# A two-layer transformer kernel on one core: the weights' stage split in two, and the expert stage's TensorE order and row tables rearranged

### Which function is being tuned?

```python
mod = (silu(c) @ wmod).reshape(4, 6, 1, -1)           # per layer: shifts, scales, gates
ga = (2 * (ga >= 0) - 1) * jnp.maximum(jnp.abs(ga), 0.25)   # gb the same
h = layernorm(x) * (1 + ca) + sa
x = x + ga * attention(h)
h = layernorm(x) * (1 + cb) + sb
x = x + gb * ffn(h)
# ffn of layer 1, the expert stage:
xn = batchnorm(x2) * gamma + beta
q = (xn @ w_q.T).reshape(b, n, 2, h, kd).transpose(2, 0, 1, 3, 4)
sim = einsum('pbnhd,hkpd->pbnhk', q, keys)            # 2 sides, 8 heads, 32 keys
s, i = top_k(sim, 8)                                  # on both sides, then of the 64 sums
scores, pk = top_k(all_scores, 8)
idx = take_along_axis(i_x * 32 + i_y, pk)
o = gelu(einsum('bnd,bnhkd->bnhk', inputs, key_in[idx])) * softmax(scores)
out = einsum('bnhk,bnhkd->bnd', o, key_out[idx])
```

### What does the change do?

The weights' stage keeps the loads and products that the first steps of the attention stage need: the small weights, wmod of layer 0, the layer 1 projections, the first batch of X. The expert weights (keys, key_in, w_q, key_out), the other batches of X, the second layer's modulation, the gates' bounds and the similarity product w_sim move into the attention stage, to the cycle in which the first operands are loaded; their work is on TensorE, ScalarE and GpSimd there, and their tiles lie in the memory of `probs`. The stores of the second projection chunk beyond the first head group are issued behind the first load. In the expert stage the sums of a chunk run in a row, followed by the turned picks, the output and then the dots of w+1 with the similarities of w+3 (two buffers of `sim`); all 16 groups of hot_a are made on VectorE (`near_rows` is gone); half of find_top moves ahead of the tables.

```diff
-                sp.dma_start(c8[0:B, :], d["L0_c"]).then_inc(small, 16)
-                sp.dma_start(c8[B:2 * B, :], d["L1_c"]).then_inc(small, 16)
                 sp.dma_start(wuq[:, :], d["L0_attn_W_uq"]).then_inc(small, 16)
                 sp.dma_start(wo[:, :], d["L0_attn_W_o"]).then_inc(small, 16)
+                sp.dma_start(wdq[:, :], d["L0_attn_W_dq"]).then_inc(small, 16)
+                sp.dma_start(wuv[:, :], d["L0_attn_W_uv"]).then_inc(small, 16)
+                sp.dma_start(wuk[:, :], d["L0_attn_W_uk"]).then_inc(small, 16)
+                sp.dma_start(wdkv[:, :], d["L0_attn_W_dkv"]).then_inc(small, 16)
                 sp.dma_start(brow[:, :], d["L0_ffn_bias"].rearrange("(a c) -> a c", a=1)).then_inc(small, 16)
-                sp.dma_start(wdq[:, :], d["L0_attn_W_dq"]).then_inc(small, 16)
-                sp.dma_start(wdkv[:, :], d["L0_attn_W_dkv"]).then_inc(small, 16)
-                sp.dma_start(wuk[:, :], d["L0_attn_W_uk"]).then_inc(small, 16)
-                sp.dma_start(wuv[:, :], d["L0_attn_W_uv"]).then_inc(small, 16)
-                for j, name in enumerate(("wq", "wk", "wv", "wo")):
-                    sp.dma_start(w1[:, j, :], d[f"L1_attn_{name}"]).then_inc(small, 16)
-                for b in range(B):
-                    sp.dma_start(k.X[:, b * TB:(b + 1) * TB, :],
-                                 d["L0_attn_x"][b].rearrange("(n p) c -> p n c", p=P)).then_inc(loaded, 16)
-                sp.wait_ge(rows_ready, 1)
-                sp.dma_start(k.rows.rearrange("l b j c -> b l j c"), rows[:, :, :, :]).then_inc(rows_out, 16)
-                sp.wait_ge(rows_out, 16)
-
-                sp.dma_start(k.mod_t[:, :, :, :], bcast(k.rows[0], 0, P)).then_inc(k.mod_in, 16)
-                sp.dma_start(k.gate_y[:, :, :], bcast(k.rows[1, :, 0, :], 0, P)).then_inc(k.mod_in, 16)
-                sp.dma_start(k.gate[:, :, :], bcast(k.rows[1, :, 3, :], 0, P)).then_inc(k.mod_in, 16)
+                sp.dma_start(k.X[:, 0:TB, :], d["L0_attn_x"][0].rearrange("(n p) c -> p n c", p=P)).then_inc(k.x_in[0], 16)
 
             @block.scalar
             def _(act):
-                for layer in range(2):
-                    act.dma_start(wmod[:, layer, :], d[f"L{layer}_wmod"]).then_inc(loaded, 16)
-                for side in range(2):
-                    for g in range(2):
-                        act.dma_start(keys[:, g, side, :],
-                                      d["L1_ffn_keys"][4 * g:4 * g + 4, :, side, :]
-                                      .rearrange("h k d -> (h k) d")).then_inc(loaded, 16)
-                act.dma_start(kin[:, :, :], d["L1_ffn_key_in"].rearrange("(a b) c -> a b c", b=EB)).then_inc(loaded, 16)
-                for half in range(2):
-                    act.dma_start(k.key_out[half * EA:(half + 1) * EA, :, :],
-                                  d["L1_ffn_key_out"].rearrange("(a b) c -> a b c", b=EB)).then_inc(loaded, 16)
-                act.dma_start(wq[:, :, :], d["L1_ffn_w_q"].rearrange("(s p) c -> p s c", p=P)).then_inc(loaded, 16)
-                act.dma_start(k.w_f0[:, :], d["L0_ffn_weight"]).then_inc(loaded, 16)
-                act.dma_start(k.bn_w[:, 0:1], d["L1_ffn_gamma"].rearrange("(c a) -> c a", a=1)).then_inc(loaded, 16)
-                act.dma_start(k.bn_w[:, 1:2], d["L1_ffn_beta"].rearrange("(c a) -> c a", a=1)).then_inc(loaded, 16)
+                act.dma_start(c8[0:B, :], d["L0_c"]).then_inc(small, 16)
+                act.dma_start(c8[B:2 * B, :], d["L1_c"]).then_inc(small, 16)
+                act.dma_start(k.wmod[:, 0, :], d["L0_wmod"]).then_inc(k.wmod_in[0], 16)
+                for j, name in enumerate(("wq", "wk", "wv", "wo")):
+                    act.dma_start(w1[:, j, :], d[f"L1_attn_{name}"]).then_inc(w1_in, 16)
+                act.dma_start(k.wmod[:, 1, :], d["L1_wmod"]).then_inc(k.wmod_in[1], 16)
...
                 pe.wait_ge(taken, 1)
                 nc.tensor.matmul(pb[6][:, 0:C], wdq[:, :], wuq_t[:, :], start=True, stop=True)
                 nc.tensor.matmul(pb[6][:, C:2 * C], wuq_t[:, :], wdq[:, :], start=True, stop=True)
@@ -234,26 +203,17 @@
                 pe.wait_ge(taken, 2)
                 nc.tensor.matmul(pb[7][0:L, 0:C], wuk[:, :], aq_t[:, :], start=True, stop=True)
                 nc.tensor.matmul(pb[7][:, 2 * C:3 * C], wdkv[:, :], veff[:, :], start=True, stop=True).then_inc(turned, 1)
+                pe.wait_ge(k.wmod_in[0], 16)
                 pe.wait_ge(taken, 3)
-                nc.tensor.matmul(pb[7][:, C:2 * C], wdkv[:, :], keff_t[:, :], start=True, stop=True).then_inc(turned, 1)
-
+                for j in range(6):
+                    last = nc.tensor.matmul(pb[3][:, j * B:(j + 1) * B], k.wmod[:, 0, j * C:(j + 1) * C],
+                                            sil[:, 3, 0:B], start=True, stop=True)
+                last.then_inc(turned, 1)
                 pe.wait_ge(taken, 4)
-                for layer in range(2):
-                    for j in range(6):
-                        at = (6 * layer + j) * B
-                        last = nc.tensor.matmul(pb[0][:, at:at + B], wmod[:, layer, j * C:(j + 1) * C],
-                                                sil[:, 3, layer * B:(layer + 1) * B], start=True, stop=True)
-
-                for layer in range(2):
-                    last = nc.tensor.matmul(pb[1 + layer][0:B, :], sil[:, 3, layer * B:(layer + 1) * B],
-                                            wmod[:, layer, 2 * C:6 * C], start=True, stop=True)
-                last.then_inc(turned, 1)
-                pe.wait_ge(taken, 5)
-                for s in range(2 * HS):
-                    side, h = s // HS, s % HS
-                    last = nc.tensor.matmul(pb[7][:, s * NK:(s + 1) * NK], wq[:, s, :],
-                                            keys_t[:, 2 * (h // 4) + side, (h % 4) * NK:(h % 4 + 1) * NK],
-                                            start=True, stop=True)
+                nc.tensor.matmul(pb[5][:, 0:C], wdkv[:, :], keff_t[:, :], start=True, stop=True).then_inc(turned, 1)
+                pe.wait_ge(w1_in, 4 * 16)
+                for j in range(4):
+                    last = nc.tensor.transpose(pb[2][:, j * P:(j + 1) * P], w1[:, j, :], k.ident[:, :])
...
+                def load_experts():
+                    for side in range(2):
+                        for g in range(2):
+                            sp.dma_start(k.keys[:, g, side, :],
+                                         d["L1_ffn_keys"][4 * g:4 * g + 4, :, side, :]
+                                         .rearrange("h k d -> (h k) d")).then_inc(k.big_in, 16)
+                    sp.dma_start(k.kin, d["L1_ffn_key_in"].rearrange("(a b) c -> a b c", b=EB)).then_inc(k.big_in, 16)
+                    sp.dma_start(k.wq, d["L1_ffn_w_q"].rearrange("(s p) c -> p s c", p=P)).then_inc(k.big_in, 16)
+                    for half in range(2):
+                        sp.dma_start(k.key_out[half * EA:(half + 1) * EA, :, :],
+                                     d["L1_ffn_key_out"].rearrange("(a b) c -> a b c", b=EB)).then_inc(k.big_in, 16)
...
+
+                def load_x(b):
+                    sp.dma_start(k.X[:, b * TB:(b + 1) * TB, :],
+                                 d["L0_attn_x"][b].rearrange("(n p) c -> p n c", p=P)).then_inc(k.x_in[b], 16)
+
+                def spread_rows():
+                    sp.wait_ge(rows_ready, 1)
+                    sp.dma_start(k.rows.rearrange("l b j c -> b l j c"), k.rows_sb[:, :, :, :]).then_inc(rows_out, 16)
+                    sp.wait_ge(rows_out, 16)
+                    sp.dma_start(k.mod_t[:, :, :, :], bcast(k.rows[0], 0, P)).then_inc(k.mod_in, 16)
+                    sp.dma_start(k.gate_y[:, :, :], bcast(k.rows[1, :, 0, :], 0, P)).then_inc(k.mod_in, 16)
+                    sp.dma_start(k.gate[:, :, :], bcast(k.rows[1, :, 3, :], 0, P)).then_inc(k.mod_in, 16)
...
-                sp.dma_start(trig[:, :, :], d["trig"]).then_inc(trig_in, 16)
+                load_experts()
+                load_x(1)
                 for cycle in range(FIRST, LAST):
                     for s, u, step in project_steps(cycle):
                         for w in range(2):
-                            if step == s_low(s, w):
+                            if step == s_low(s, w) and s:
                                 store_part(s, u, w)
+                            if step == s_low(s, w) and not s:
+                                store_first(u, w)
+                                if u + 1 < CHUNKS:
+                                    store_others(u, w)
                     if cycle == -LEAD:
                         load(0, (0,))
-                        for quad in range(1, OPS):
-                            load(quad, (0, 1))
+                        for w in range(2):
+                            store_others(CHUNKS - 1, w)
+                        load(1, (0, 1))
+                        spread_rows()
+                        load(2, (0, 1))
+                        for b in range(2, B):
```

(184 more changed lines are left out.)

102 lines of the change are left out of this document (53 added, 49 removed).

### What did one profiled run look like?

The page is one execution under the profiler, slowest core; times in us unless marked ns, Lnnn a source line. Parts: engine busy times, 40 slices in busy tenths (PEclk is TensorE's granted clock), DMA queues, the critical chain, the costliest instruction groups (busy, mean ns, idle before and its releaser), DMA issues. The chain is left out here.

```text
span 1802.6 us, 46015 instructions
## 1 busy us (share of the span) xinstructions
PE 1366.1 (76%) x18566; PEld 664.4 (37%) x18566; DVE 1292.1 (72%) x4238; ACT 996.3 (55%) x1708; POOL 491.4 (27%) x923
## 2 busy tenths in 40 slices
PE   3437898888888888888999899997517666767565
PEld 2212333333333323333333333332215455545555
DVE  1147787787787778688777777760896987899881
ACT  0204767666766766666766776666343444435440
POOL 0401433543543454444442342323100000000000
PEclk9657999999999999999999999999657777767776
DMA  5430411410410221220131131100000000000000
GB/s 139 129 114 1 144 44 39 143 33 28 139 49 28 80 82 53 81 80 28 37 130 48 34 130 51 49 8 1 1 1 4 9 9 3 9 9 9 4 10 14
DMA packets 76450, 90.22 MB, mean 50 GB/s; under 512 B 9150, under 2 KB 56583, under 8 KB 75791
## 3 DMA queue, kind: packets, MB, share of 16 engines
q1 hardware_dynamic: 70586, 82.17, 14.0%
q10 hardware_dynamic: 5652, 5.11, 1.1%
HBM read 46.62 MB, written 39.86 MB: 48 GB/s over the span
## 5 line engine op out<-in xcount | busy, mean ns | idle before, releaser
L1104 ACT ACTIVATE probs<-psum 128x512 f32<-128x512 f32 x1152 | 621.9, 596 | 305.6 <-PE psum L1334 302.9
L945 DVE TENSOR_REDUCE neg_two<-psum 128x2 f32<-128x1024 f32 (+3 forms) x480 | 495.5, 1078 | 167.9 <-PE psum L1291 167.2
L1334 PE MATMUL psum<-qop,kop 112*128 112x512 bf16 (+7 forms) x1536 | 360.0, 335 | 13.2 <-ACT probs L1104 12.8
L869 POOL TENSOR_SCALAR_AFFINE_SELECT probs<-probs 128x256 f32<-128x256 f32 (+1 forms) x640 | 230.4, 367 | 382.1 <-ACT probs L1104 368.1
L1354 PE MATMUL psum<-probs,vop 128*32 128x512 f32 (+3 forms) x3072 | 316.9, 508 | 4.1 <-ACT out_sb L1111 3.5
L945 DVE TENSOR_REDUCE neg_max<-psum 128x2 f32<-128x768 f32 (+3 forms) x224 | 194.0, 914 | 107.2 <-PE psum L1291 106.5
L2006 PE MATMUL psum<-x_wts,x_hot_a 64*64 64x16 f16 x8192 | 111.0, 193 | 170.7 <-issue 147.2
L1291 PE MATMUL psum<-kop,qop 48*128 48x512 bf16 (+3 forms) x1536 | 184.7, 341 | 39.4 <-DVE Y L987 17.6
L1334 PEld LDWEIGHTS psum<-qop,kop 112*128 112x128 bf16 (+1 forms) x1536 | 108.9, 98 | 241.8 <-ACT probs L1104 160.7
L1279 PE MATMUL psum<-mask_a,ident 128*128 128x128 bf16 x1024 | 107.2, 226 | 106.4 <-DVE neg_two L945 42.3
L2006 PEld LDWEIGHTS psum<-x_wts,x_hot_a 64*64 64x64 f16 x8192 | 105.3, 142 | 179.3 <-issue 177.2
(11 more groups left out here) (222 smaller groups left out, 1718.6 us busy)
## 6 DMA issues: line engine op xcount, KB each, us to landing
q_products<-p_parts SPq DMA_DIRECT2D x28, 384.0 KB, 3.4
k_products<-p_parts SPq DMA_DIRECT2D x28, 384.0 KB, 3.8
qop<-q_products SPq DMA_DIRECT2D x64, 144.0 KB
kop<-k_products SPq DMA_DIRECT2D x62, 144.0 KB
qop<-q_products SPq DMA_DIRECT2D x64, 96.0 KB
kop<-k_products SPq DMA_DIRECT2D x62, 96.0 KB
q_products<-p_parts SPq DMA_DIRECT2D x14, 256.0 KB, 3.8
k_products<-p_parts SPq DMA_DIRECT2D x14, 256.0 KB, 3.9
```

What stands on the lines that cost most here:

```text
L869: nc.gpsimd.affine_select(out=block_of, in_=block_of, compare_op=ALU.is_ge, fill=0.0, base=0, pattern=[[0, block_of.shape[1]], [1, P]], ch ...
L945: ins = nc.vector.tensor_reduce(dst, ring_pair(job)[:, :, at:at + len(pairs) * w] .rearrange("p b (i k) -> p b i k", k=w), AX.X, ALU.max, ...
L1104: nc.scalar.activation(probs[:, n % PBUF, :], score[n % SCORES], ACT.Exp, scale=float(DH) ** -0.5).then_inc(exped, 1)
L1334: last = nc.tensor.matmul(score[n % SCORES][:, at:at + wide], kop[quad % OPS][rows, place(h), key * P:(key + 1) * P], qop[quad % OPS][rows ...
```

### How long did it take before?

| what | value |
|---|---|
| median of three executions | 1802.74 us |
| profiled execution, time / span | 1804.3 us / 1802.6 us |
| busy, share of the span: PE / DVE / ACT / POOL | 76% / 72% / 55% / 27% |
| weights' stage, 0 to 55 us: busy PE / DVE / ACT | 24.0 / 11.7 / 1.9 us |
| expert stage, 1465 to 1525 us (one chunk): busy PE / DVE / ACT | 39.6 / 50.7 / 26.0 us, granted clock 0.70 |
| in that chunk, ScalarE's work on the rows of hot_a (L1757, L1762) | 6.3 + 10.8 us (the second straddles the edge: 5.4 us each) |
| in that chunk, VectorE's groups of hot_a (L1904) | 10 in 3.4 us |
| in that chunk, dots (L1967) and similarities (L1958) on PE | 8.8 + 5.4 us |

### What did the forecast say?

The prediction took TensorE's serial row, 56.5 us a chunk, to bound the expert stage, with VectorE at about 54. Gains of 29 us at the start and 16 in the expert stage gave 1758 us, range 1736 to 1778.

### What happened to the run time?

Change in run time: -4.7%.

The kernel took 1717.87 us (four executions, 1717.07 to 1720.66) against 1804.39 us before in the same comparison: ratio 0.9526, 95% interval 0.9503 to 0.9548, 86.5 us less. The range given ended at 1736 us; the gain is nearly twice the forecast.

A forecast was written before the change was run, and what follows sets the result against it.

The forecast's parts named there:

- the sum: Whole kernel: 29 us gained at the start and 16 us counted in the expert stage, giving 1758 us.
- a discount on the expert stage: Expert stage: 22 us in sum, of which only 16 counted, since the wait for ScalarE may be longer.
- The start, 29 us forecast: Kernel start: fewer loads, in by 8 to 10 us, then 12 us of products; statistics near 23 us, 31 us earlier.
- contention of the moved loads: Start: the moved loads compete with the first stores and may cost a little; 31 us earlier statistics, gain 29 us.
- The expert stage, 16 us forecast: Expert stage: five chunks gain 2 us each, the last two 4 and 6, first tables 2 us earlier; 16 counted.
- the new period: Expert stage, TensorE per chunk: 28 sums, 5 turned picks, 7.4 output, 14 dots and similarities, about 2 waiting: 56.5 us.
- The wait for ScalarE: Expert stage: TensorE waits about 2 us per chunk while ScalarE spreads the next tables' ids before taking the dots.
- the old period: Expert stage before the change: one chunk takes 58.5 us, with TensorE idle 8.4 us at its end.
- the last two periods: Expert stage: the two chunks that have no similarities left gain 4 and 6 us.
- VectorE as the second bound: Expert stage: VectorE's own work comes to about 54 us a chunk, beside TensorE's 56.5 us.
- tables made on VectorE would be ready some 2 us earlier: Expert stage: 11.7 us off ScalarE cost VectorE 2.0 us; tables ready some 2 us earlier relative to the picks.
- The way to the other side: Expert stage: small matmuls short of instructions, dots behind output and ScalarE; chunks 63 us, start gaining only 20 us, 1815 us.

### Why was the prediction wrong, and what in it was right?

The forecast was 1758 us, 45 us less than before: 29 from the start and 16 from the expert stage. Measured: 1717.87 us against 1804.39. The gain has two causes of like size. At the start the first layer no longer waits for the expert stage's weights and their products, so its first statistics came at 18.9 us in place of 54.0. In the expert stage TensorE no longer stands idle while the tables are made: a chunk took 54.2 us in place of 58.9 in the mean of the first five, and 51.8 and 46.7 in place of 59.1 and 57.4 in the last two. In the old order the picks from which the tables are made were turned behind both halves of the sums and the dots, and only the output (7.4 us) ran while the tables were made; now the output and the dots do, 22.4 us together. With the new expert stage alone the kernel took 1763.1 us, 39.4 less than the kernel before beside it; the rest, 43.6 us by the profiles' spans of 1762.2 and 1718.6 us, came with the new start.

The step that failed is the sum: both mechanisms were right, and its terms were too small. Between the two profiles the kernel gained 84.0 us, 39 more than forecast. Of these, 11.3 lie in the start and the attention stage, 13.5 in the first five chunks (4.7 us each where 2 were put), 8.0 in the last two (18.0 where 10 were put), and 6 are a discount on the expert stage that nothing measured bears out.

*The start, 29 us forecast: mechanism right, size short.* It said that the loads kept would be in by 8 to 10 us and that some 12 us of products would follow, statistics near 23 us. TensorE started at 6.9 us and 12.0 us of products followed; the statistics came at 18.87 us, 35.2 us earlier in place of 31, and then 2 us were taken off for contention of the moved loads, of which the 39 us gained by the first scores show nothing. Both sources can be read from the traces: the work that waits for the loads moved from 26.5 to 6.9 us (19.6 us), and what follows up to the statistics shrank from 27.5 to 12.0 us (15.5 us). These 12.0 us hold products of the small weights too, which before ran from 18.2 to 20.8 us, ahead of the wait until 26.5; so the 12 us forecast came out right in size, if not in what it was made of. The moved TensorE work did vanish in the wait for the first operands, as forecast: it ran from 43.3 to 63.5 us, and the first scores still waited 4.2 us for their DMA. That wait also ended 3.4 us sooner against the statistics, which the forecast had no term for; whether the later stores, issued behind the first load, or something else shortened it wasn't tried. Of the remaining microseconds to the first sums, 2.6 lie in the expert stage's own lead-in (62.5 us before, 59.9 after), near the 2 forecast. The 1.7 us inside the attention stage are less than the same code differs by from run to run: with the old start kept, the expert stage began at 1285.4 us in one profile and 1288.4 in another. They are left unexplained.

*The expert stage, 16 us forecast, 39 to 44 measured: this is where most of the sum failed.* The reasoning took the right picture, TensorE working through its row without idle time before the sums, but the sizes were off, all one way. First the new period: 28 us of sums, 5 of turned picks, 7.4 of output and 16 of dots with a wait for ScalarE made 56.5. Measured in the mean of five chunks: 27.1, 4.7, 7.4 and 15.0, in all 54.2. The 28 was the row of the last chunk before (28.1 us), longer than the 26.2 to 27.8 us of these five. The wait for ScalarE was there, about 2 us, as forecast; without it dots and similarities took 13 us where 14 were put. One reason can be read from the traces: in the old order the first similarities and dots stood behind the small matmuls, ran at a granted clock of 0.50 and took 2.07 and 1.98 us; behind the output they ran at 1.00 and took 1.13 and 1.08. Second, the old period was taken from one chunk of 58.5 us; the mean of five was 58.9. So the first five chunks gained 4.7 us each, not 2. Third, the last two periods gained 7.2 and 10.7 us where 4 and 6 were put. Both have no similarities left, and the last has half of find_top left and no more; VectorE stayed 99% and 97% busy, so the new order follows its shrinking work down to 46.7 us, while the old one stayed at 57.4 with VectorE 82% busy. Last, the discount of 6 us "since the wait for ScalarE may be longer" had no row behind it.

*VectorE as the second bound: right.* It was said to have about 54 us of its own work; it was 98% busy in a period of 54.2 us. But the forecast treated the two engines as two separate bounds and took the larger. By the chain of waits the chunk is held by a loop through both: gates to split ids on VectorE (28.2 us), the spread on ScalarE (2.3 us), dots and the first half of the sums on TensorE (23.8 us). With 1.7 us more of dots on TensorE per chunk the period took 2.2 us more, with 2.0 us more of tables on VectorE 1.4, and either made the kernel 16 us slower. That the loop was missed did not spoil the number: TensorE's row, with the wait for ScalarE that the forecast had in it, adds up to the same 54.2 us.

*What the rows of ScalarE were worth.* The forecast said that tables made on VectorE would be ready some 2 us earlier, and counted that once, before the first sums, where it came. Per chunk it came to nothing by itself: moving only the rows to VectorE, in the kernel before, took 1801.35 us against 1802.52. By the traces the only buffer of similarities then held up the dots until `find_top` was through, a wait that ScalarE's rows had covered. With the rows put back on ScalarE ahead of the dots, all else new, the kernel took 1801.59 us, because the dots behind the output then waited 13.6 us for that engine. With the dots put back between two halves of the sums, all else new, it took 1768.95 us, with VectorE and TensorE waiting for each other in turn. The mean of the first five periods tells it in a line: before 58.9 us, rows alone 58.6, all but the rows 66.2, all but the order 61.8, all of it 54.2.

So the order needs the rows off ScalarE, and rows alone bring nothing. That the rest is worth nothing without the order is not shown: in the kernel with the dots between the halves, 8.3 us of find_top that the change had moved ahead stand between the last gates and the tables. The old order with the rows on VectorE, a second buffer and find_top whole was not run; I estimate 56.8 us a chunk for it, the 58.7 us of a chunk with the rows alone less 1.9 us of wait behind the held buffer. How the 4.7 us per chunk divide between order and buffer stays open.

*The way to the other side*, chunks of 63 us by the small matmuls in a row running short of instructions: it didn't come about. They do run in bursts of 128 with idle time of 1.2 to 2.8 us between, but in the old order as well; the row of 1024 took 26.2 to 27.7 us in the chunks where the gates didn't hold it, two halves 23.4 to 25.5. The dots did stand behind the output and ScalarE, at a price of about 2 us a chunk.

### What carries over to other kernels?

Where engines hand a chunk's work round, find the loop that closes from one chunk to the next and add up what each engine does on it; then ask what else each engine has to do meanwhile. A wait that is removed from such a loop gains only up to the next resource in line, here, by the traces, a single buffer held for 16.4 us, so parts of a change that lie on one loop can't be priced singly and added. Parts in separate stretches can: the start and the expert stage added up here within 3 us. When one part is taken out to price it, check that what is left doesn't put other work on the loop, as the first half of find_top did. A price is best taken from several like chunks and not from one or from the kernel's last, and a discount without a row behind it is best left off.

The Trainium skill, Perfetto Trace Analysis, section "Optimization Strategies", advises to optimize the engines that block the critical path to keep the matmul engine going. For one engine alone that did not pay here: ScalarE's rows stood last before the sums by 4.3 us, and taking them away changed nothing (1801.35 us against 1802.52). With the order changed as well, TensorE's idle time of 8.4 us before the sums was gone and the chunk gained 4.7 us.

### What did the runs show of the hardware?

The small matmuls of the sums come in bursts of 128, each with its weight load, at 1.88 us a burst, and 1.2 to 2.8 us of idle time that no wait explains lie between bursts; past the first in a row, a burst starts every 3.5 to 4.0 us. In the Trainium skill, Runtime: NRT & Kernel Launch, section "Instruction fetch mechanics", an engine's instructions are refilled in blocks of 256 and the cost of crossing a block is called mostly hidden. 128 matmuls with 128 weight loads are 256 instructions, so the size agrees. That the idle time is this refill is argued from the count and was not tested; if it is, the cost is not hidden here, where TensorE is busy for 14.1 of the 27.7 us of the last chunk's row.

TensorE's granted clock in one chunk of the kernel after: from 1485.0 to 1495.4 us, in the row of sums with 4.9 us busy of 10.4, it was 0.50 of full speed, the lower of the two levels; in the output from 1499.3 to 1506.6 us, busy throughout, 1.00. A pair of matmuls for the similarities took 2.07 us behind the small matmuls of the kernel before, at 0.50, and 1.13 us behind the output of the kernel after, at 1.00.
